# Both maximum pairs of an attention step between its second and third score

## The chip, the cores and the metric

The kernel runs on one core of a Trainium2 chip. The metric is the time of one execution in device microseconds (us), as the median of several runs. Beside the times there is the profile of one execution. The engines are TensorE (PE in the profile, its weight loads PEld), VectorE (DVE), ScalarE (ACT), GpSimd (POOL) and SyncE (SP), which issues most DMAs.

## The reference

One transformer layer on x of shape (4, 1024, 128) in float32. First a layer norm and an attention with 16 heads of 8 elements each, with rotary factors on q and k, then a layer norm and an expert layer in which each token takes one of 8 experts.

```python
x = x + _L0_attn_ref(_layernorm(x, axis=-1), L0_attn_Wq, L0_attn_Wk, L0_attn_Wv, L0_attn_Wo)
x = x + _L0_ffn_ref(_layernorm(x, axis=-1), L0_ffn_wr, L0_ffn_br, L0_ffn_w1, L0_ffn_b1, L0_ffn_w2, L0_ffn_b2)
```

The attention is a softmax over all keys, per head:

```python
scores = jnp.einsum('bhqd,bhkd->bhqk', q, k) / math.sqrt(hd)
attn = jax.nn.softmax(scores, axis=-1)
ctx = jnp.einsum('bhqk,bhkd->bhqd', attn, v)
```

The expert layer takes the expert with the largest router score, and computes `gelu(x w1 + b1) w2 + b2` with its weights.

## The kernel before

The program has four stages with a barrier between them: `project_inputs` (norm, q, k, v, and q and k cut into bf16 pieces), `attend`, `route` (output projection, second norm, router, sorting of rows by expert) and `expert_ffn`. The change lies in `attend`.

`attend` runs 16 iterations, one for each batch and group of four heads. An iteration has 16 steps: two halves of the queries (512 each) by eight tiles of 128 keys. The softmax needs the largest score of each query ahead of the exponentials, so the kernel computes all scores twice:

- **Maximum pairs** (`max_pair`, L596 to L606). Two matmuls of 56 rows each, one on rows 0 to 55 and one on rows 64 to 119 of the array, give the scores of 128 queries against 1024 keys in one of two buffers `m_ps[u % 2]`. VectorE reduces a buffer to the negated maximum (L542) and increments `m_free`. Pair u waits until the reduction of pair u - 2 has read its buffer (L601). An iteration has 32 pairs, 16 to each half; they belong to the next iteration (i + 1).
- After 16 reductions VectorE transposes the maxima (L548), GpSimd cuts them into three bf16 pieces (L517 to L524), and SyncE stores them to DRAM and loads them as three extra rows of the q stack (`store_shift`, L448 to L456). The scores of the next iteration then come out already shifted.
- **Scores** (`score_tile`, L608 to L625). One matmul of 75 rows, 128 keys by 512 queries, for one head, into one of three banks `s_ps`. Tile n waits for the exponential that last read its bank (L620). Tile 0 of an iteration waits also for its stacks and for the shift rows of the first half, tile 32 for those of the second (L612 to L617).
- **Exponentials** on ScalarE (L578), one for each score tile, into `probs[t % 2]`. Twice an iteration ScalarE copies the finished context (L568).
- **Value products** (`probs_v`, L627 to L636). Four heads, each with 9 columns of weights on its own strip of 32 columns of the array, in float32; the profile shows eight matmul records for a step. They add up over the eight key tiles of a half in `o_ps`.

TensorE's order is written out by hand in `iteration` (L638 to L650). A step t begins with the value product of tile t. Then come four scores, tiles 4t + 7 to 4t + 10 (`LEAD` is 7), so the scores run ahead of the value product, and from step 14 on they belong to the next iteration. In each step two maximum pairs, 2(t mod 8) and 2(t mod 8) + 1, stand among the scores: one behind the first (k = 0), one behind the second (k = 1). At t = 0 the first of them waits for its stacks (`max_in`). The last iteration has no pairs. Ahead of iteration 0 stand its own 32 pairs and the first seven scores (L652 to L656).

SyncE's queue in an iteration: the shift rows of the second half, then the stacks for the pairs after next (12 loads), those for the next iteration's scores (6 loads and v), the first context store, the shift rows of the first half, the second context store. Each of the engines takes its own queue in order and waits by semaphores.

Of the kernel before, what the change touches and what calls it, by code (L numbers as in the profile page):

```python
# [21 lines left out]
TILES = S // P  # L22
# [23 lines left out]
def s_bank(par, n):  # L46

    return (n + par) % SBANKS


def s_last_user(i, par, n):

    if n >= SBANKS:
        return i * (STEPS * G) + (n - SBANKS + 1)
    last = max(m for m in range(STEPS * G) if s_bank(1 - par, m) == s_bank(par, n))
    return (i - 1) * (STEPS * G) + (last + 1)
# [338 lines left out]
def attend(nc, max_q, max_k, exp_q, exp_k, v_sb, max_in, exp_in, parts_out, v_out, q_parts, k_parts, v_ones, shift_rows,  # L395
# [7 lines left out]
    with ExitStack() as ctx:  # L403
# [190 lines left out]
        @block.tensor  # L594
        def _(pe):
            def max_pair(m, par, hf, u, prev=True):  # L596

                qc, j = 4 * hf + u // G, u % G
                if prev or u >= 2:

                    pe.wait_ge(m_free, 2 * M_HALF * m + M_HALF * hf + u - 1)  # L601
                for kh in range(2):
                    rows = slice(64 * kh, 64 * kh + MAX_ROWS)
                    last = nc.tensor.matmul(m_ps[u % 2][:, kh, :], max_q[par][rows, j, qc * P:(qc + 1) * P],  # L604
                                            max_k[par][rows, j, kh * HALF:(kh + 1) * HALF], start=True, stop=True)
                last.then_inc(m_ready, 1)  # L606

            def score_tile(i, par, n):  # L608

                if n >= TILES_PER_IT:  # L610
                    i, par, n = i + 1, 1 - par, n - TILES_PER_IT
                if n == 0:  # L612

                    pe.wait_ge(exp_in[par], (i + (2 - par)) * ((EXP_LOAD + VLOAD) // 2))
                    pe.wait_ge(shift_in[0], SHIFT_LOAD * (i + 1))
                if n == TILES_PER_IT // 2:
                    pe.wait_ge(shift_in[1], SHIFT_LOAD * (i + 1))  # L617
                if not (isinstance(i, int) and i == 0 and n < SBANKS):

                    pe.wait_ge(exp_done, s_last_user(i, par, n))  # L620
                t, j = n // G, n % G
                hf, kc = t // TILES, t % TILES
                nc.tensor.matmul(s_ps[s_bank(par, n)][:], exp_k[par][0:SCORE_ROWS, j, kc * P:(kc + 1) * P],  # L623
                                 exp_q[par][0:SCORE_ROWS, j, hf * HALF:(hf + 1) * HALF],
                                 start=True, stop=True).then_inc(s_ready, 1)  # L625

            def probs_v(i, par, t, first):  # L627
                pe.wait_ge(exp_done, TILES_PER_IT * i + G * (t + 1))
                if t % TILES == 0 and not (first and t == 0):

                    pe.wait_ge(ctx_copied, 2 * i + t // TILES)
                kc = t % TILES
                for j in range(G):
                    last = nc.tensor.matmul(o_ps[j * QUAD:j * QUAD + VW, :], v_sb[par][:, kc, j, :],  # L634
                                            probs[t % 2][:, j, :], start=(kc == 0), stop=(kc == TILES - 1))
                last.then_inc(pv_done, 1)  # L636

            def iteration(i, par, first=False, last=False):  # L638
                for t in range(STEPS):
                    hf = t // TILES  # L640
                    probs_v(i, par, t, first)
                    for k in range(G):
                        n = G * t + LEAD + k
                        if not (last and n >= TILES_PER_IT):
                            score_tile(i, par, n)
                        if k < 2 and not last:
                            if t == 0 and k == 0:

                                pe.wait_ge(max_in[1 - par], (i + 2 + par) * (MAX_LOAD // 2))
                            max_pair(i + 1, 1 - par, hf, 2 * (t % TILES) + k)  # L650

            pe.wait_ge(max_in[0], MAX_LOAD)  # L652
            for u in range(2 * M_HALF):
                max_pair(0, 0, u // M_HALF, u % M_HALF, prev=u >= M_HALF)
            for n in range(LEAD):
                score_tile(0, 0, n)  # L656
            iteration(0, 0, first=True)
            with pe.Fori(0, NIT // 2 - 1) as pair:
                iteration(2 * pair + 1, 1)
                iteration(2 * pair + 2, 0)  # L660
            iteration(NIT - 1, 1, last=True)
# [660 lines left out]
```

## Time and profile before

| what | value |
|---|---|
| median of 3 runs | 1081.06 us (1080.55 to 1081.82) |
| profiled execution, its own time | 1077.89 us |
| its span | 1075.3 us |
| mean granted TensorE clock | 0.916 of full speed |
| TensorE busy | 942.2 us |
| VectorE busy | 797.0 us |
| ScalarE busy | 659.5 us |
| reductions L542 | 512, 601.9 us, mean 1220 ns |
| exponentials L578 | 1024, 577.5 us |
| score matmuls L623 | 1024, mean 389 ns |
| value product matmuls L634 | 2048, mean 596 ns |
| pair matmuls L604 | 1024, mean 401 ns |

The times of the engines lie beside each other and don't add up to the span. Matmuls are pipelined: one that lasts 0.39 us is followed by the next before it ends, so what a matmul costs is read from start to start. A row of the timeline that stands for several instructions (x2, x8) gives their busy time together. The number in brackets at its end is the idle time of the engine just before, with what ended it.

### The profile page before, as it was taken

The numbers are of one execution on the slowest core, as the hardware profiler recorded it, in microseconds if no ns is written. First come the engines' busy times: TensorE is split into PE (matmuls) and PEld (weight loads), VectorE is DVE, ScalarE is ACT, GpSimd is POOL, SyncE is SP. The second block draws the span as 40 slices with busy tenths as digits, with TensorE's granted clock in tenths as the row PEclk, the third lists the DMA queues.
The fourth block names the chain that finished last, engine by engine and source line by source line (L and its number), as shares of the span: only waits on it lengthen the run. The fifth ranks groups of instructions, "written<-read, shape, count | busy, mean of one in ns | idle before, by whom it ended". The sixth has DMA issues, their size and how long they took to land. (4 is left out here: it accounts for less than half of the span.)

```text
span 1075.3 us, 20019 instructions
## 1 busy us (share of the span) xinstructions
PE 942.2 (88%) x5185; PEld 316.0 (29%) x5186; DVE 797.0 (74%) x1174; ACT 659.5 (61%) x1212; POOL 153.2 (14%) x274
## 2 busy tenths in 40 slices
PE   3635899999999999999999999999997577549996
PEld 2310122222222222222222222222212466426664
DVE  7829788888888888888888888888840456636664
ACT  2320588888888888888888888888886111023331
POOL 4540000000000000000000000000000133314443
PEclk9765799999999999999999999999999566569999
DMA  3554223141331413314133141331430943132221
GB/s 108 185 194 131 69 63 104 49 130 50 90 102 49 129 48 92 101 50 129 49 92 99 51 129 48 92 97 53 129 104 26 340 125 121 39 92 74 69 66 35
DMA packets 62172, 102.24 MB, mean 95 GB/s; under 512 B 19914, under 2 KB 40781, under 8 KB 55904
## 3 DMA queue, kind: packets, MB, share of 16 engines
q1 hardware_dynamic: 58752, 95.06, 31.0%
q0 software_dynamic: 2816, 6.32, 1.6%
q10 hardware_dynamic: 576, 0.53, 0.2%
q8 instruction: 13, 0.21, 0.1%
q14 instruction: 15, 0.12, 0.0%
HBM read 76.55 MB, written 25.84 MB: 95 GB/s over the span
## 5 line engine op out<-in xcount | busy, mean ns | idle before, releaser
L542 DVE TENSOR_REDUCE neg_max<-m_ps 128x1 f32<-128x1024 f32 x512 | 601.9, 1220 | 102.6 <-PE m_ps L604 101.1
L578 ACT ACTIVATE probs<-s_ps 128x512 f32<-128x512 f32 x1024 | 577.5, 599 | 158.5 <-PE s_ps L623 138.4
L623 PE MATMUL s_ps<-exp_q,exp_k 75*128 75x512 bf16 x1024 | 353.1, 389 | 3.6 <-ACT probs L578 3.6
L634 PE MATMUL o_ps<-probs,v_sb 128*9 128x512 f32 x2048 | 268.6, 596 | 0.9 <-ACT probs L578 0.7
L604 PE MATMUL m_ps<-max_k,max_q 56*128 56x512 bf16 x1024 | 206.8, 401 | 30.0 <-DVE neg_max L542 16.4
L623 PEld LDWEIGHTS s_ps<-exp_q,exp_k 75*128 75x128 bf16 x1024 | 78.2, 97 | 343.1 <-ACT probs L578 286.1
L517 POOL TENSOR_TENSOR neg_pieces<-neg_t,zero_row 128x32 bf16<-128x32 f32 x32 | 8.0, 250 | 676.5 <-DVE neg_t L548 676.5
L604 PEld LDWEIGHTS m_ps<-max_k,max_q 56*128 56x128 bf16 x1024 | 49.5, 93 | 154.7 <-DVE neg_max L542 86.0
L634 PEld LDWEIGHTS o_ps<-probs,v_sb 128*9 128x9 f32 x2048 | 30.4, 88 | 106.6 <-ACT probs L578 90.5
L1174 DVE TENSOR_TENSOR pre<-h_ps,b_sb 128x512 f32<-128x512 f32 x40 | 27.7, 692 | 45.5 <-PE h_ps L1228 45.5
L1207 ACT COPY x_t<-xt_ps 128x128 f32<-128x128 f32 x40 | 10.6, 265 | 71.6 <-PE xt_ps L1236 71.6
L1228 PE MATMUL h_ps<-w_sb,x_t 128*128 x80 | 46.4, 663 | 8.1 <-issue 5.6
L1157 POOL DMA_INDIRECT out<-final,row_res x40 | 39.9, 998 | 21.0 <-POOL gate_pool L1154 16.6
L1254 PE MATMUL y_ps<-w_sb,hid_t 128*128 x320 | 42.5, 276 | 0.3 <-issue 0.2
L381 PE MATMUL qk_ps<-xn_t,wqk_sb 128*128 128x512 f32 x32 | 24.7, 943 | 16.7 <-ACT xn_t L347 16.7
L1254 PEld LDWEIGHTS y_ps<-w_sb,hid_t 128*128 128x128 f32 x320 | 38.9, 192 | 0.7 <-issue 0.7
L1214 ACT ACTIVATE hid<-pre 128x512 f32<-128x512 f32 x40 | 25.2, 630 | 21.7 <-DVE pre L1174 21.7
L974 PE MATMUL ct_ps<-ident_sb,raw 128*128 128x128 f32 x128 | 25.9, 388 | 13.0 <-DMA raw<-ctx_raw 9.4
L798 POOL DMA_INDIRECT sorted_rows<-rows,slot x32 | 31.2, 976 | 9.0 <-issue 8.1
L974 PEld LDWEIGHTS ct_ps<-ident_sb,raw 128*128 128x128 f32 x128 | 24.8, 213 | 14.3 <-DMA raw<-ctx_raw 9.7
L811 DVE CAST before_sb<-before_f 128x256 bf16<-128x256 f32 x1 | 0.3, 294 | 38.3 <-PEq L403 38.3
L1182 DVE COPY hid_t<-ht_ps 128x512 f32<-128x512 f32 x40 | 27.3, 681 | 0.3 <-PE ht_ps L1244 0.3
(117 smaller groups left out, 479.1 us busy)
## 6 DMA issues: line engine op xcount, KB each, us to landing
max_q<-q_parts SPq DMA_DIRECT2D x68, 192.0 KB
max_k<-k_parts SPq DMA_DIRECT2D x68, 192.0 KB
exp_q<-q_parts SPq DMA_DIRECT2D x48, 192.0 KB
exp_k<-k_parts SPq DMA_DIRECT2D x48, 192.0 KB
ctx_raw<-ctx_sb SPq DMA_DIRECT2D x32, 256.0 KB, 3.1
raw<-ctx_raw SPq DMA_DIRECT2D x8, 1024.0 KB, 5.9
q_parts<-qk_pieces SPq DMA_DIRECT2D x4, 768.0 KB, 3.5
k_parts<-qk_pieces SPq DMA_DIRECT2D x4, 768.0 KB, 3.6
```

Source lines behind the costliest of these rows:

```text
L542: nc.vector.tensor_reduce(neg_max[:, hf, col:col + 1], m_ps[u % 2][:], mybir.AxisListType.XY, ALU.max, negate=True).then_inc(m_free, 1)
L578: nc.scalar.activation(probs[t % 2][:, j, :], s_ps[s_bank(par, n)][:], ACT.Exp, scale=QK_SCALE).then_inc(exp_done, 1)
L604: last = nc.tensor.matmul(m_ps[u % 2][:, kh, :], max_q[par][rows, j, qc * P:(qc + 1) * P], max_k[par][rows, j, kh * HALF:(kh + 1) * HALF], ...
L623: nc.tensor.matmul(s_ps[s_bank(par, n)][:], exp_k[par][0:SCORE_ROWS, j, kc * P:(kc + 1) * P], exp_q[par][0:SCORE_ROWS, j, hf * HALF:(hf + ...
L634: last = nc.tensor.matmul(o_ps[j * QUAD:j * QUAD + VW, :], v_sb[par][:, kc, j, :], probs[t % 2][:, j, :], start=(kc == 0), stop=(kc == TIL ...
L798: nc.gpsimd.indirect_dma_start(sorted_rows, bass.IndirectOffsetOnAxis(ap=slot[h][:, c:c + 1], axis=0), rows[h][:, c, :], None).then_inc(se ...
L974: last = nc.tensor.transpose(ct_ps[:, c * NG + g, :], raw[h][:, g, c * P:(c + 1) * P], ident_sb[:])
L1157: nc.gpsimd.indirect_dma_start(out, bass.IndirectOffsetOnAxis(ap=token, axis=0), final[p][:], None, bounds_check=B * S - 1, oob_is_err=Fal ...
L1174: nc.vector.tensor_tensor(pre[p % 2][:], h_ps[p % 2][:], b1_sb[:, bass.ds(e, 1), :].rearrange("p o f -> p (o f)"), ALU.add).then_inc(pre_r ...
L1182: nc.vector.tensor_copy(hid_t[p % 2][:], ht_ps[p % 2][:]).then_inc(ht_copied, 1)
L1228: nc.tensor.matmul(h_ps[p % 2][:], x_t[p][:], w1_sb[:, bass.ds(e, 1), :].rearrange("p o f -> p (o f)"), start=True, stop=True).then_inc(h_ ...
L1254: last = nc.tensor.matmul(y_ps[p % 2][:, 0:D], hid_t[p % 2][:, f, :], w2_sb[:, bass.ds(e, 1), f, :].rearrange("p o d -> p (o d)"), start=( ...
```

## The change

In each step, the first pair moves from behind the first score to behind the second, and stands there right ahead of the second pair. The order value product, score, pair, score, pair, score, score becomes value product, score, score, pair, pair, score, score. The wait for the maximum stacks at t = 0 moves with the first pair. The instructions, their operands and their semaphore values stay.

```diff
--- before.py
+++ after.py
@@ -643,11 +643,12 @@
                         n = G * t + LEAD + k
                         if not (last and n >= TILES_PER_IT):
                             score_tile(i, par, n)
-                        if k < 2 and not last:
-                            if t == 0 and k == 0:
+                        if k == 1 and not last:
+                            if t == 0:
 
                                 pe.wait_ge(max_in[1 - par], (i + 2 + par) * (MAX_LOAD // 2))
-                            max_pair(i + 1, 1 - par, hf, 2 * (t % TILES) + k)
+                            for u in range(2):
+                                max_pair(i + 1, 1 - par, hf, 2 * (t % TILES) + u)
 
             pe.wait_ge(max_in[0], MAX_LOAD)
             for u in range(2 * M_HALF):
```

## Rows read from the trace of the kernel before

**Rows 1.** The page: busy time by engine, and the group of reductions.
```profile
PE 942.2 (88%) x5185; PEld 316.0 (29%) x5186; DVE 797.0 (74%) x1174; ACT 659.5 (61%) x1212; POOL 153.2 (14%) x274
...
L542 DVE TENSOR_REDUCE neg_max<-m_ps 128x1 f32<-128x1024 f32 x512 | 601.9, 1220 | 102.6 <-PE m_ps L604 101.1
```

**Rows 2.** Stretches: busy time of each engine, instruction counts, clock, DMA share.
```profile
400.00:500.00 100.00, 100.00 (x572) 22.07 (x575) 84.75 (x77) 82.59 (x148) 3.96 (x16) 1.00 0.33 88
```

**Rows 3.** Timeline of one step: start, duration (us), engine, line, operation [idle before].
```profile
506.28 0.39 PE L623 MATMUL s_ps<-exp_q,exp_k 75*128 75x512 bf16 x1
...
506.60 0.39 PE L604 MATMUL m_ps<-max_k,max_q 56*128 56x512 bf16 x2
...
506.70 2.37 ACT L578 ACTIVATE probs<-s_ps 128x512 f32<-128x512 f32 x4 [0.43 <-PE s_ps L623]
...
506.92 0.39 PE L623 MATMUL s_ps<-exp_q,exp_k 75*128 75x512 bf16 x1
...
507.03 2.36 DVE L542 TENSOR_REDUCE neg_max<-m_ps 128x1 f32<-128x1024 f32 x2 [0.45 <-PE m_ps L604]
...
507.24 0.39 PE L604 MATMUL m_ps<-max_k,max_q 56*128 56x512 bf16 x2
...
507.56 0.61 PE L623 MATMUL s_ps<-exp_q,exp_k 75*128 75x512 bf16 x2
...
508.10 1.05 PE L634 MATMUL o_ps<-probs,v_sb 128*9 128x512 f32 x8
...
509.08 0.39 PE L623 MATMUL s_ps<-exp_q,exp_k 75*128 75x512 bf16 x1
...
537.11 0.39 PE L623 MATMUL s_ps<-exp_q,exp_k 75*128 75x512 bf16 x1
```

**Rows 4.** Timeline of the last iteration, which has no pairs.
```profile
799.35 0.82 PE L623 MATMUL s_ps<-exp_q,exp_k 75*128 75x512 bf16 x3
...
799.77 2.06 ACT L578 ACTIVATE probs<-s_ps 128x512 f32<-128x512 f32 x4 [0.31 <-PE s_ps L623]
...
800.42 0.39 PE L623 MATMUL s_ps<-exp_q,exp_k 75*128 75x512 bf16 x1 [0.26 <-ACT probs L578]
```

**Rows 5.** Timeline of the start of the attention stage.
```profile
78.28 0.16 PEld L604 LDWEIGHTS m_ps<-max_k,max_q 56*128 56x128 bf16 x4 [13.80 <-issue]
...
78.31 1.04 PE L604 MATMUL m_ps<-max_k,max_q 56*128 56x512 bf16 x4 [13.64 <-PEq L190]
...
79.03 10.28 DVE L542 TENSOR_REDUCE neg_max<-m_ps 128x1 f32<-128x1024 f32 x9
...
80.32 0.61 PE L604 MATMUL m_ps<-max_k,max_q 56*128 56x512 bf16 x2 [0.97 <-DVE neg_max L542]
```

**Rows 6.** Timeline at the ends of halves and at a context copy.
```profile
97.26 0.21 DVE L548 STREAM_TRANSPOSE neg_t<-neg_max 128x32 f32<-128x32 f32 x1
...
97.40 13.63 DVE L542 TENSOR_REDUCE neg_max<-m_ps 128x1 f32<-128x1024 f32 x12
...
498.62 2.36 DVE L542 TENSOR_REDUCE neg_max<-m_ps 128x1 f32<-128x1024 f32 x2 [0.45 <-PE m_ps L604]
...
501.11 0.21 DVE L548 STREAM_TRANSPOSE neg_t<-neg_max 128x32 f32<-128x32 f32 x1
...
521.21 0.58 ACT L568 COPY ctx_sb<-o_ps 128x512 f32<-128x512 f32 x1
...
523.44 0.21 DVE L548 STREAM_TRANSPOSE neg_t<-neg_max 128x32 f32<-128x32 f32 x1
...
523.85 2.36 DVE L542 TENSOR_REDUCE neg_max<-m_ps 128x1 f32<-128x1024 f32 x2 [0.20 <-PE m_ps L604]
```

**Rows 7.** An iteration's first score, its last load, and the stretch after it.
```profile
478.24 0.39 PE L623 MATMUL s_ps<-exp_q,exp_k 75*128 75x512 bf16 x1
...
510.60 0.28 SPq L455 DMA_DIRECT2D exp_q<-shift_rows  x1
...
512.00:520.00 8.00, 8.00 (x48) 1.75 (x47) 6.66 (x7) 6.55 (x12) 0.00 (x0) 1.00 0.00 0
```

## The prediction

> **What bounds the kernel now.** I read the page's shares first, then the stretches of the attention stage, then one step of it instruction by instruction, and last its two ends. TensorE is busy 942.2 us, 88% of the span, VectorE 74%, ScalarE 61% [rows 1]. A stretch of the attention stage says it more sharply: TensorE busy 100.00 of 100 us, granted clock 1.00, VectorE 85, ScalarE 83 [rows 2]. Busy all the time doesn't mean streaming all the time, so the timeline has to say what TensorE's 100 us consist of. The chain of waits reaches only over the expert layers and tells nothing of this stage.
>
> One attention step, start to start, on TensorE [rows 3]: score to pair 506.28 to 506.60, pair to score to 506.92, score to pair to 507.24, pair to two scores to 507.56, these two to the value product 508.10, the value product to the next score 509.08. So four changes cost 0.32 us each, the two scores together 0.54, and the value product 0.98. From 506.28 to 537.11 lie eleven steps, 30.83 us, or 2.803 us a step.
>
> How long does one score take when another score follows? The last iteration has three in a row: duration 0.82 for three against 0.39 for one, so (0.82 - 0.39)/2 = 0.215 us from start to start [rows 4]. 0.54 is then 0.215 + 0.325. Every change between kinds of matmul (score on the whole array, pair on two halves of its rows, value product on four strips of its columns) costs 0.322 - 0.214 = 0.108 us more than a repetition. There are six changes in a step: value product to score, score to pair, pair to score, score to pair, pair to score, score to value product. These gaps lie inside what the page calls busy, and nothing else limits the step: ScalarE idles 0.43 us and VectorE 0.45 us in it, both waiting for TensorE [rows 3].
>
> **What the change does to TensorE's order.** Value product, score, pair, score, pair, score, score becomes value product, score, score, pair, pair, score, score. No instruction is added, no DMA is touched, and no wait value alters; the wait for the maximum stacks at t = 0 still stands ahead of the first pair. Two of the six changes go, if pair to pair is a repetition like score to score. The bare order, start to start, is then 0.214 (score, score) + 0.322 (to pair) + 0.214 (pair, pair) + 0.322 (to score) + 0.214 (score, score) + 0.322 (to value product) + 0.977 = 2.585 us.
>
> **Is pair to pair a repetition?** Only the start of the stage shows it, where matmuls run at a slower pace. The first two pairs need no wait and stand as four matmuls of 1.04 us; a single pair there lasts 0.61 [rows 5]. The second started 1.04 - 0.61 = 0.43 us after the first, which is 2 x 0.215: what a repetition costs at half the pace, with nothing for a change. So I take 0.214; the dear end is 0.322, as between different kinds. The page "TensorE: Matmul & The Clock Gate" of the Trainium skill, in its part on row and column tiling ("The mechanism"), says that a weight load overlaps a running matmul only when it goes to other row groups; both pairs load the same two, so by it the second pair's loads wait and the dear end would hold. This case's start speaks against it: the four loads from 78.28 on took 0.16 us together and were over at 78.44, 0.3 us before the second pair began at 78.74 [rows 5]. It is the first rival below.
>
> **What is late next: VectorE's reductions.** Pair 1 of a step writes the buffer that the second reduction of the step before reads, and waits for its end. Today that wait is over early: this reduction ends at 507.03 + 2.36 = 509.39, and the next pair 1 starts 2.80 after the one at 507.24, at 510.04 [rows 3]. After the change pair 1 wants to start 0.214 us behind pair 0. The terms: pair 0 to the first reduction's start is 0.43 us (506.60 to 507.03), both reductions 2.36 us [rows 3]. From a reduction's end to the pair that waits for it: the first one of the stage starts at 79.03, lasts 1.22, ends at 80.25, and the third pair starts at 80.32, so 0.07 us [rows 1, 5]. The second reduction thus lets pair 1 go at 0.43 + 2.36 + 0.07 = 2.86 us after pair 0 of the step before; the bare order brings it at 2.585 + 0.214 = 2.80. It is late by 0.06, and since a delay in one step moves pair 0 of the next one as well, the period comes from the round over two steps: reduction's end to pair 1 0.07, pair 1 to score 0.322, to score 0.214, to value product 0.322, to score 0.977, to score 0.214, to pair 0 0.322, to the reduction 0.43, both reductions 2.36. The sum is 5.231, or 2.616 us a step. This is 0.03 above the bare order; I take 2.616. If the wait costs nothing it is 2.585; with 0.05 for the wait, as from an exponential's end to its score (799.77 + 0.60 to 800.42 [rows 4]), 2.606; with 0.15, 2.656.
>
> **ScalarE.** It takes its first tile of a step 0.43 us after the first score (506.28, 506.70) and follows every 0.49 us, one lasting 0.60: three gaps and one duration, 2.06 us for four [rows 4]. So 2.06 fits in 2.616. Scores reuse a bank of three. The last score of a step waits for the exponential that starts with the first: 0.43 + 0.60 + 0.05 = 1.08 after the first score, and stands in the new order at 0.214 + 0.322 + 0.214 + 0.322 + 0.214 = 1.29. The second score, 0.43 earlier than now, needs an exponential of the step before, at most 2.06 + 0.43 - 2.616 before this step's first score: over. In the two steps of an iteration with the context copy, the value product waits for the copy's end. The copy follows the first exponential by 0.49 and lasts 0.58 [rows 6], so its end lets the value product go at 0.43 + 0.49 + 0.58 + 0.05 = 1.55 us after the first score, and it would come at 1.61 or later: it just fits.
>
> **VectorE at a half's end.** The transpose stands between two reductions. Once it started 0.13 us after the last reduction's end (498.62 + 2.36 = 500.98, then 501.11), and when reductions waited behind it the next started 0.14 after it (97.26, 97.40) [rows 6]. In the new order the last reduction ends 2.79 - 2.616 = 0.17 after pair 0, so the next can start at 0.17 + 0.13 + 0.14 = 0.44 against 0.43: nothing. At the loop's turn the nearest row is 523.44 to 523.85 with the pair as its cover; if those 0.41 us were all needed, the slip is 0.17 + 0.03 + 0.41 - 0.43 = 0.18 us once an iteration, at most 15 x 0.18 = 2.7 us. I take zero, as at 97.40, and keep 2.7 for the range.
>
> **Transfers.** They run by their own time and don't get faster. Step 14 opens the next iteration's scores and needs its stacks and the shift rows. In the iteration whose first score is at 478.24, the shift rows' own load, the last of its loads, is issued at 510.60, and from 512 to 520 no DMA moves [rows 7]: all has landed 512 - 478.24 = 33.8 us after the iteration's first score. The score that needs it stands at 14 x 2.803 + 0.21 = 39.5 now and at 14 x 2.616 + 0.21 = 36.8 after the change. The slack falls from 5.7 to 3.0 us and is not used up.
>
> **The sum.** Pairs run in 15 of 16 iterations: of 512 reductions [rows 1] 32 belong to the pairs ahead of the first iteration, which leaves 480, two a step, 240 steps. Each gains 2.803 - 2.616 = 0.187, together 44.9 us. The last iteration, which has no pairs, the projection, the routing and the experts stay. The profiled execution took 1077.89 us, 2.6 more than its span: 1077.89 - 44.9 = 1033.0. The median of the runs, 1081.06, is 3.2 above that execution, so I forecast 1036.
>
> **Rivals.** (a) The second pair's load is not hidden: pair to pair 0.322, only one change saved. Then pair 1 comes at 2.693 + 0.322, past the 2.86 that VectorE needs, and the step is 2.693: 240 x 0.110 = 26.4 us, 1055. For it: no row at full pace, and in the new order the second pair carries a wait that the first two didn't. Against it: rows 5, and scores that carry waits and still follow each other at 0.215. (b) Slower: the wait of pair 1 on VectorE. TensorE takes its queue in order, so both last scores, the value product and the next step stand behind it, and VectorE then waits for them in turn. The round costs half of what is added to its 0.07; from 0.07 + 2 x (2.803 - 2.616) = 0.44 us between reduction's end and pair on, it is slower than before. With 0.50, 2.831 a step, 240 x 0.028 = 6.7 us, 1088. The 0.07 and 0.05 rows speak against so long a time. (c) The gain is taken back at step 14: if stacks or shift rows land 5.7 us later than now, each iteration lasts what it does today: 1081. The issues show no sign of it, only a slack cut in half. That the order isn't what it says can't well be: both pairs sit in one branch behind the second score.
>
> **Chances.** Forecast 0.76; (a) 0.12, (b) 0.04, (c) 0.04; 0.04 for a mixture, say a few tenths of a microsecond each time the order meets a late buffer, between 1045 and 1070. The forecast's own range is 2.585 to 2.656 a step with up to 2.7 us at the turns: 240 steps gain 240 x 0.218 = 52.3 at best and 240 x 0.147 = 35.3 less 2.7 = 32.6 at worst, which gives 1029 to 1048. Taking in (a) gives 1028 to 1056, which leaves out little more than a tenth. A change of over 0.2%, 2.2 us, is about what a measurement here can tell from none: faster 0.92, same 0.04, slower 0.04.
>
> **What would show it.** In the new timeline a step of about 2.62 us; two scores of 0.60 together, then the two pairs, four matmuls, at about 0.60 to 0.63 together, and the next score 0.32 + 0.21 to 0.24 behind the first pair. VectorE idle about 0.26 us a step instead of 0.45 and ScalarE about 0.25. Four pair matmuls that last 0.71 would mean (a); pair 1 starting far over 0.24 behind pair 0, (b); a TensorE gap in step 14, (c). I am wrong altogether if the step stays at 2.80: then the 0.108 us isn't bound to the change of kind.

## The result and the profile after

| | before | after |
|---|---|---|
| median | 1080.8 us (1078.05 to 1081.82, 4 runs) | 1035.17 us (1032.42 to 1039.08, 4 runs) |
| ratio, 95% interval | | 0.9584 [0.9546, 0.9623] |
| span of the profiled execution | 1075.3 us | 1030.7 us |

The change takes 4.2% off; 1036 was forecast. The page after, which answers to [rows 1]: shares by engine, then the reductions, scores and pairs (busy us, mean ns of one, idle before them and its cause).

```profile
PE 898.4 (87%) x5185; PEld 297.0 (29%) x5186; DVE 795.6 (77%) x1174; ACT 635.9 (62%) x1212; POOL 153.5 (15%) x274
...
L542 DVE TENSOR_REDUCE neg_max<-m_ps 128x1 f32<-128x1024 f32 x512 | 601.6, 1219 | 59.9 <-PE m_ps L604 58.8
...
L623 PE MATMUL s_ps<-exp_q,exp_k 75*128 75x512 bf16 x1024 | 311.7, 386 | 3.6 <-ACT probs L578 3.6
...
L604 PE MATMUL m_ps<-max_k,max_q 56*128 56x512 bf16 x1024 | 170.9, 398 | 30.2 <-DVE neg_max L542 16.4
```

TensorE issues the same number of matmuls and is busy 43.8 us less. A shorter busy time with the same work shows that part of what the page called busy was not streaming. VectorE's reductions take what they took, and its idle time before them falls from 102.6 to 59.9 us. The share of TensorE's time goes from 88% to 87%: this number alone would have hidden both the problem and the gain.

Two steps of the changed kernel follow, TensorE, its weight loads, ScalarE and VectorE, to be read against [rows 3]. A row for several instructions runs from the start of the first to the end of the last, with the short gaps between them; it is not their busy time alone, as was said ahead of the rows.

```profile
475.41 0.60 PE L623 MATMUL s_ps<-exp_q,exp_k 75*128 75x512 bf16 x2
475.94 0.31 PEld L604 LDWEIGHTS m_ps<-max_k,max_q 56*128 56x128 bf16 x4 [0.42 <-issue]
475.95 0.61 PE L604 MATMUL m_ps<-max_k,max_q 56*128 56x512 bf16 x4
...
476.49 0.61 PE L623 MATMUL s_ps<-exp_q,exp_k 75*128 75x512 bf16 x2
...
477.02 1.04 PE L634 MATMUL o_ps<-probs,v_sb 128*9 128x512 f32 x8
...
478.00 0.61 PE L623 MATMUL s_ps<-exp_q,exp_k 75*128 75x512 bf16 x2
478.43 2.20 ACT L578 ACTIVATE probs<-s_ps 128x512 f32<-128x512 f32 x4 [0.43 <-PE s_ps L623]
478.54 0.10 PEld L604 LDWEIGHTS m_ps<-max_k,max_q 56*128 56x128 bf16 x2 [0.42 <-issue]
478.54 0.64 PE L604 MATMUL m_ps<-max_k,max_q 56*128 56x512 bf16 x4
478.79 0.10 PEld L604 LDWEIGHTS m_ps<-max_k,max_q 56*128 56x128 bf16 x2 [0.16 <-DVE neg_max L542]
478.97 2.35 DVE L542 TENSOR_REDUCE neg_max<-m_ps 128x1 f32<-128x1024 f32 x2 [0.24 <-PE m_ps L604]
479.11 0.60 PE L623 MATMUL s_ps<-exp_q,exp_k 75*128 75x512 bf16 x2
479.65 1.04 PE L634 MATMUL o_ps<-probs,v_sb 128*9 128x512 f32 x8
480.63 0.61 PE L623 MATMUL s_ps<-exp_q,exp_k 75*128 75x512 bf16 x2
```

Both pairs now take 0.61 us, one repetition (0.61 - 0.39 = 0.22) behind the other. The steps alternate: 475.41 to 478.00 is 2.59, 478.00 to 480.63 is 2.63. In the longer one the second pair's loads come late, at 478.79, with VectorE named as what released them, and the pairs take 0.64. In the shorter one they are late too, but in time. The row of 0.31 us at 475.94 holds them, and a window that leaves out the first pair's loads shows them alone, 0.21 us behind the first pair's matmuls:

```profile
476.16 0.10 PEld L604 LDWEIGHTS m_ps<-max_k,max_q 56*128 56x128 bf16 x2
```

The wait costs nothing there and about 0.03 us in the next step. This is the round over two steps.

VectorE's timeline at the ends of two halves answers to [rows 6]:

```profile
455.12 0.21 DVE L548 STREAM_TRANSPOSE neg_t<-neg_max 128x32 f32<-128x32 f32 x1
455.51 4.79 DVE L542 TENSOR_REDUCE neg_max<-m_ps 128x1 f32<-128x1024 f32 x4 [0.18 <-PE m_ps L604]
...
476.24 0.21 DVE L548 STREAM_TRANSPOSE neg_t<-neg_max 128x32 f32<-128x32 f32 x1
476.38 2.36 DVE L542 TENSOR_REDUCE neg_max<-m_ps 128x1 f32<-128x1024 f32 x2
```

At 476.24, in the middle of VectorE's loop, the next reduction starts 0.14 us after the transpose. At 455.12, where the loop turns, it takes 0.39, although the pair for it had started at 454.92 and was ready at about 455.35. TensorE pays in the step after, where the pairs take 0.80 instead of 0.61 to 0.64:

```profile
454.92 0.61 PE L604 MATMUL m_ps<-max_k,max_q 56*128 56x512 bf16 x4
...
456.00 1.05 PE L634 MATMUL o_ps<-probs,v_sb 128*9 128x512 f32 x8
456.97 0.60 PE L623 MATMUL s_ps<-exp_q,exp_k 75*128 75x512 bf16 x2
457.51 0.80 PE L604 MATMUL m_ps<-max_k,max_q 56*128 56x512 bf16 x4
458.24 0.61 PE L623 MATMUL s_ps<-exp_q,exp_k 75*128 75x512 bf16 x2
458.78 1.04 PE L634 MATMUL o_ps<-probs,v_sb 128*9 128x512 f32 x8
```

456.00 to 458.78 is a step of 2.78 us. Fourteen such steps stand in the trace, one at each turn of VectorE's loop; they last 2.68 to 2.82 us, eleven of them 2.75 to 2.78. Between two of them fifteen steps last 39.12 us (458.78 to 497.90), 2.608 each.

### The profile page after: what moved, and what is told of

Same layout as the page of the kernel before. It is cut to its first block and busy times, and to the rows that moved or that the text cites. A ratio compares the mean times of both kernels' runs of the same rounds, so it can differ in the third digit from the quotient of the medians.

```text
span 1030.7 us, 20019 instructions
## 1 busy us (share of the span) xinstructions
PE 898.4 (87%) x5185; PEld 297.0 (29%) x5186; DVE 795.6 (77%) x1174; ACT 635.9 (62%) x1212; POOL 153.5 (15%) x274
## 5 line engine op out<-in xcount | busy, mean ns | idle before, releaser
L542 DVE TENSOR_REDUCE neg_max<-m_ps 128x1 f32<-128x1024 f32 x512 | 601.6, 1219 | 59.9 <-PE m_ps L604 58.8
L578 ACT ACTIVATE probs<-s_ps 128x512 f32<-128x512 f32 x1024 | 553.9, 597 | 137.6 <-PE s_ps L623 132.9
L623 PE MATMUL s_ps<-exp_q,exp_k 75*128 75x512 bf16 x1024 | 311.7, 386 | 3.6 <-ACT probs L578 3.6
L604 PE MATMUL m_ps<-max_k,max_q 56*128 56x512 bf16 x1024 | 170.9, 398 | 30.2 <-DVE neg_max L542 16.4
L623 PEld LDWEIGHTS s_ps<-exp_q,exp_k 75*128 75x128 bf16 x1024 | 60.3, 97 | 291.0 <-ACT probs L578 288.9
L355 ACT COPY v_stage<-v_ps 128x128 f32<-128x128 f32 x32 | 5.8, 304 | 36.4 <-PE v_ps L387 23.0
```

What stands on the lines that cost most here:

```text
L542: nc.vector.tensor_reduce(neg_max[:, hf, col:col + 1], m_ps[u % 2][:], mybir.AxisListType.XY, ALU.max, negate=True).then_inc(m_free, 1)
L578: nc.scalar.activation(probs[t % 2][:, j, :], s_ps[s_bank(par, n)][:], ACT.Exp, scale=QK_SCALE).then_inc(exp_done, 1)
```

## The experiments

Two theories were to be told apart. Mine: a change between kinds of matmul costs 0.108 us, a repetition nothing, so the count of changes gives the step, with the round over VectorE and the three score banks as further bounds. The rival: the gain comes from where scores and pairs stand, or from standing together for another reason than their kind. The diffs below are of the branch in `iteration` unless they say otherwise. Step times are from start to start of the value products in each trace.

| kernel | order behind the value product | changes | step, us | ratio to before |
|---|---|---|---|---|
| before | s p s p s s | 6 | 2.803 | 1 |
| e1 | s p s s p s | 6 | 2.80 | 1.0006 [0.9983, 1.003] |
| e10 | p s p s s s | 5 | 2.70 | 0.9811 [0.9764, 0.9857] |
| changed | s s p p s s | 4 | 2.608 | 0.9584 [0.9546, 0.9623] |
| changed, again (e11) | s s p p s s | 4 | 2.61 | 0.9574 [0.9538, 0.961] |
| e2 | s p p s s s | 4 | 2.61 | 0.9584 [0.9538, 0.963] |
| e3 | s s s p p s | 4 | 2.61 | 0.9623 [0.9579, 0.9666] |
| e4 | p p s s s s | 3 | 2.915 | 1.0293 [1.0245, 1.0342] |

**e1, six changes with two scores together.**

```diff
-                        if k < 2 and not last:
+                        if k in (0, 2) and not last:
...
-                            max_pair(i + 1, 1 - par, hf, 2 * (t % TILES) + k)
+                            max_pair(i + 1, 1 - par, hf, 2 * (t % TILES) + k // 2)
```

> The kernel before with its second pair one score later: score, pair, score, score, pair, score. Two scores now stand together, as in the changed kernel, but there are still six changes between kinds of matmul in a step. My theory (each change costs 0.108 us, repetitions nothing) expects 2.80 us a step and the time of the kernel before, ratio 0.998 to 1.002. The rival that the gain comes from where pairs and scores stand, the second score reaching ScalarE sooner, expects a good part of the gain, a step of 2.61 to 2.70 us and a ratio of 0.958 to 0.98.

The step is 2.80 and the time that of before. Another place for the pairs, with as many changes, brings nothing. (Seven steps of the trace last 3.02; they are explained at e3.)

**e2 and e3, both pairs together elsewhere.**

```diff
-                        if k == 1 and not last:
+                        if k == 0 and not last:
```

(and `k == 2` for e3.)

> The changed kernel with both pairs together behind the first score: score, pair, pair, score, score, score. Four changes, as in the changed kernel. My theory expects its step, 2.61 us, and its ratio to before, 0.958 (0.954 to 0.963): the round over VectorE has the same terms. The rival that the place matters expects another step: a second score 0.64 us later should then cost some tenths of a microsecond a step, up to 2.80.

> The changed kernel with both pairs together behind the third score: score, score, score, pair, pair, score. Four changes again. My theory expects 2.61 us a step and the ratio of the changed kernel, 0.958 (0.954 to 0.963). The rival of the place expects another step than between two and two scores.

e2 agrees with the changed kernel: same alternation of 2.59 and 2.63, same ratio. e3 has the same steps, but its ratio is 0.4% higher than forecast, still inside the interval that I gave it with a median at its edge. Its trace names the cause: seven steps of 3.24 us, one in each second iteration. In them a third score, the second of the next iteration, stands 1.08 us behind the first instead of 0.43 and waits for ScalarE. The code says why: the bank is `(n + par) % SBANKS`, so when par goes from 1 to 0 the next iteration's first score takes the bank used two tiles before, not three, and one place less is free. 7 x 0.63 = 4.4 us is 0.4%. The kernel before and the changed one have both pairs between the first score and the third, and hide it. With one pair there it is hidden in part: the same seven steps are 0.22 us longer than the others in e1 (3.02) and e10 (2.92), 1.5 us in all. Where the kernels keep four changes, that is the one way seen in which the place matters.

**e10, five changes.** The first pair moves ahead of the scores (with the wait for its stacks), the second behind the first score.

```diff
+                    if not last:
...
+                        max_pair(i + 1, 1 - par, hf, 2 * (t % TILES))
                     for k in range(G):
...
-                        if k < 2 and not last:
...
+                        if k == 0 and not last:
+                            max_pair(i + 1, 1 - par, hf, 2 * (t % TILES) + 1)
```

> A dose between before and after: pair, score, pair, score, score, score behind the value product, which makes five changes of kind in a step. My theory expects 2.803 less 0.108, 2.69 to 2.70 us. The fourth score stands 1.07 us behind the first, just where its bank comes free (1.08). The value product stands 1.39 us behind the first score, and in the two steps of an iteration with the context copy it waits until 1.55, 30 x 0.16 = 4.8 us. So 240 x 0.105 less 4.8, 20 us, a ratio of 0.981. A theory in which the gain needs the pairs together expects no gain here, 1.00.

2.70 us and 0.9811. The pairs stand apart here, and half of the gain came all the same, less the context copies, most of whose steps last 2.85, as expected. Eight of the thirty last about 2.96, which was not expected: there the value product starts some 0.15 us behind the copy's end instead of 0.05. Seven of the eight stand where TensorE's own loop turns or ends.

**e4, three changes.** Both pairs, with the wait, between the value product and the loop over k.

```diff
+                    if not last:
...
+                        for u in range(2):
+                            max_pair(i + 1, 1 - par, hf, 2 * (t % TILES) + u)
                     for k in range(G):
...
-                        if k < 2 and not last:
...
-                            max_pair(i + 1, 1 - par, hf, 2 * (t % TILES) + k)
```

> Both pairs right behind the value product, then four scores in a row: only three changes. If changes alone counted, the step would be 2.585 less 0.108, 2.48 us, held by the round over VectorE at 2.56, a ratio of 0.946. My theory has the three score banks besides: the fourth score waits for the exponential of the first, 0.43 + 0.60 + 0.05 = 1.08 us behind it instead of 0.64. Then the step is 0.977 + 0.214 + 0.322 + 1.08 + 0.322 = 2.915 us, 0.112 above before, and the time 27 us longer, a ratio of 1.025.

Slower than before although it has the fewest changes. The timeline of a step with the context copy shows both bounds:

```profile
401.26 0.82 PE L623 MATMUL s_ps<-exp_q,exp_k 75*128 75x512 bf16 x3
401.68 0.60 ACT L578 ACTIVATE probs<-s_ps 128x512 f32<-128x512 f32 x1 [0.96 <-PE s_ps L623]
402.18 0.58 ACT L568 COPY ctx_sb<-o_ps 128x512 f32<-128x512 f32 x1
...
402.34 0.39 PE L623 MATMUL s_ps<-exp_q,exp_k 75*128 75x512 bf16 x1 [0.26 <-ACT probs L578]
...
402.81 0.12 PEld L634 LDWEIGHTS o_ps<-probs,v_sb 128*9 128x9 f32 x8 [0.38 <-ACT ctx_sb L568]
```

The fourth score starts at 402.34, 1.08 behind the first, when its bank is free. The value product waits until 402.81 for the copy: 1.55 behind the first score. My expectation had the first bound and forgot the second. Thirty steps with 0.16 us are 4.8 us, and 27 + 5 = 32 us is the measured ratio of 1.029 instead of 1.025. The steps of the trace add up to a little more, 34 us: seven of 3.13, as in e1, and the copies at the loop's ends, as in e10, were left out too.

**e7 and e8, pairs of the same kind as scores.** In `max_pair`, for the pairs inside the steps:

```diff
+                    q, k = max_q[par], max_k[par]
+                    if scores:
+                        rows = slice(0, PRODUCTS)
+                        q, k = exp_k[1 - par], exp_q[1 - par]
...
```

> The kernel before in its own order, with the pair matmuls inside the steps reading 72 rows of the score stacks instead of 56 rows of the maximum stacks, so that pairs and scores are one kind (the whole array) and a pair's two matmuls follow each other instead of running side by side. The maxima are then those of other products; the number of instructions stays. My theory expects no cost between score and pair: 0.977 + 7 x 0.214 + 0.322 = 2.797 us a step, ratio 0.999. The rival that taking turns itself costs, by other operands, waits and banks, whatever the kind, expects 4 x 0.108 more, 3.23 us a step and a ratio of 1.095.

> The same one-kind pairs in the changed order, both between two and two scores. If the cost belongs to the change of kind, order no longer matters: 2.797 us a step, the time of the one-kind kernel in the old order, ratio 0.999. If taking turns costs 0.108 each time whatever the kind, this order is 2 x 0.108 a step faster than the old one, 240 x 0.216 = 52 us.

e7, ratio 1.002 [1.0005, 1.0036], 2.817 us a step:

```profile
401.52 0.39 PE L627 MATMUL s_ps<-exp_q,exp_k 75*128 75x512 bf16 x1
401.74 0.60 PE L608 MATMUL m_ps<-exp_q,exp_k 72*128 72x512 bf16 x2
...
402.18 0.38 PE L627 MATMUL s_ps<-exp_q,exp_k 75*128 75x512 bf16 x1
...
402.40 0.60 PE L608 MATMUL m_ps<-exp_q,exp_k 72*128 72x512 bf16 x2
...
402.83 0.59 PE L627 MATMUL s_ps<-exp_q,exp_k 75*128 75x512 bf16 x2
```

Score to pair 0.22, pair (two matmuls) to score 0.44, score to pair 0.22: no 0.108 anywhere between scores and pairs, with operands, banks and waits taking turns as before. e8, in the changed order, has 1.0023 [1.0004, 1.0043] and 2.813 us a step: with one kind the order is worth 0.004 us, against 0.195 with two. This is the cleanest of the readings: what the change saves belongs to the change of kind. The page "TensorEngine Tiling (Array Packing)" of the Trainium skill, under "Key Properties", states that changing the tiling mode, not just the tile, drains the engine. The traces here agree in that a change costs time, 0.108 us between a score and a pair; no row shows a drain as such.

Another reading would be that the weight load can't be prepared across the change. Part of it is in the traces: across a change the load starts only when its own matmul does (475.94 and 475.95), while inside a kind it can start right behind the start of the matmul before (e5 below). But late loads alone aren't dear. The second pair's loads at 476.16 start 0.01 us ahead of its own matmuls, and yet the score behind the pairs starts 0.54 us behind the first pair (475.95 to 476.49), just as in e5 below, where the same loads are 0.21 us ahead (441.75 to 442.29). What holds loads and matmul back at a change isn't shown.

**e5 and e6, half the reduction.**

```diff
-                    nc.vector.tensor_reduce(neg_max[:, hf, col:col + 1], m_ps[u % 2][:], mybir.AxisListType.XY, ALU.max,
+                    nc.vector.tensor_reduce(neg_max[:, hf, col:col + 1], m_ps[u % 2][:, 0, :], AX_X, ALU.max,
```

> The changed kernel with each reduction reading only the first bank of its pair, half of the keys, so that the maximum is that of 512 keys; nothing else is left out. It takes VectorE out of the round. My theory (bare order 2.585 us, 0.03 of it waited for VectorE) expects every step at 2.585, none of them with a second pair that waits, and 240 x 0.025 = 6 us less than the changed kernel, a ratio of 0.952 to before. The rival that VectorE doesn't hold the changed kernel expects no difference to it, 0.958. If VectorE held much more than 0.03, the step would fall below 2.585.

> The same half reduction in the kernel before, as the control: TensorE alone sets its step, so both theories expect 2.80 us a step and a ratio of 1.000 (0.998 to 1.002). A gain here would mean that VectorE already held the kernel before.

e5 0.9481 [0.9452, 0.951], e6 0.9954 [0.9933, 0.9975]. The control wasn't neutral: I had left out the 32 pairs ahead of the first iteration, where VectorE sets the pace. The first value product starts at 111.78 us in e6 and 112.44 in e5, against 117.19 before and 117.04 in the changed kernel, about 5 us. In the steps e6 is at 2.80, as forecast. In e5 each step lasts 2.59 (441.21 to 456.75 for six, 15.54 us), alternation and the steps of 2.78 are gone, and from the third value product to the last it needs 652.4 us against 658.8 in the changed kernel. So VectorE costs the changed kernel 6.4 us, in two parts: the round, and the loop's turn. The pairs of e5, where nothing waits for VectorE, stand in two rows:

```profile
441.75 0.11 PEld L604 LDWEIGHTS m_ps<-max_k,max_q 56*128 56x128 bf16 x4 [0.42 <-issue]
441.75 0.60 PE L604 MATMUL m_ps<-max_k,max_q 56*128 56x512 bf16 x4
```

All four loads are over after 0.11 us, ahead of the second pair's matmuls.

**e9, no turn.**

```diff
-            with dve.Fori(1, NIT) as m:
+            for m in range(1, NIT):
```

> The changed kernel with VectorE's loop over the iterations written out, so that its queue has no turn; its instructions and waits stay. In the changed kernel's trace every sixteenth step lasts 2.78 instead of 2.61 us, and there the reduction behind the transpose starts 0.39 us after it instead of 0.14. If the loop's turn is the cause, these steps come down to 2.61 and 14 x 0.17 = 2.4 us go, 0.23%, a ratio to before of 0.956 where the changed kernel has 0.958. If the transpose itself or another engine's loop is the cause, the steps of 2.78 stay.

> The changed kernel once more, beside the one without the loop's turn on the same chip. A ratio to before of 0.958 (0.954 to 0.962), with the steps of 2.78 us as in its first trace; should the run without the turn be faster than this one by less than 0.1%, the turn is not what these steps cost.

VectorE's timeline of e9 where the changed kernel had its turn:

```profile
453.61 2.36 DVE L542 TENSOR_REDUCE neg_max<-m_ps 128x1 f32<-128x1024 f32 x2 [0.24 <-PE m_ps L604]
456.00 0.21 DVE L548 STREAM_TRANSPOSE neg_t<-neg_max 128x32 f32<-128x32 f32 x1
456.24 2.35 DVE L542 TENSOR_REDUCE neg_max<-m_ps 128x1 f32<-128x1024 f32 x2
```

The reduction starts 0.24 behind the transpose instead of 0.39, and 2.63 behind the one of the step before: the pair's rhythm sets it again. The regular steps of 2.78 are gone. One of 2.73 (242.72 to 245.45) and one of 2.67 are left, and the changed kernel has both as well (2.73 and 2.69 at the same places): there the value product waits for the context copy, at a turn of TensorE's own loop.

```profile
244.62 0.58 ACT L568 COPY ctx_sb<-o_ps 128x512 f32<-128x512 f32 x1
...
245.45 0.12 PEld L634 LDWEIGHTS o_ps<-probs,v_sb 128*9 128x9 f32 x8 [0.53 <-ACT ctx_sb L568]
```

From the third value product to the last e9 needs 656.9 us, e11 658.8: 1.9 us less. The times don't show it: medians 1034.26 and 1034.96 us, ratios 0.9565 [0.953, 0.96] and 0.9574 [0.9538, 0.961]. By the letter of what I had written ahead, less than 0.1% between them, the turn would be acquitted. That line was drawn finer than the runs measure, and the first two steps of the profiled executions alone, where the clock rises (granted 0.54 of full speed in the changed kernel from 117 to 120 us, 0.50 in e9), differ by 1.6 us. The traces settle that the turn causes the long steps; that writing it out makes the kernel faster is not shown.

## Why the prediction was right, point by point

- **What bounds the kernel.** Right: the gaps inside TensorE's busy time. Six changes at 0.108 us stood in the step, two went. e1, e10 and the changed kernel give 6, 5 and 4 changes: 2.80, 2.70, 2.61.
- **Pair to pair is a repetition.** Right: 0.22 us at full pace. At half of it [rows 5] pointed the same way, though the 0.43 read there is too long: a window that ends at 78.69 already holds a matmul of the second pair, so it came 0.38 behind the first. Rival (a) had 0.32 and 1055 us. The rule on weight loads to the same row groups, from the page "TensorE: Matmul & The Clock Gate" of the Trainium skill, isn't borne out for two pairs in a row: in e5 all four loads take 0.11 us beside the first pair's matmuls (441.75). In the changed kernel the second pair's loads do come late, at 476.16, but they wait for the reduction, and the pair isn't held up.
- **VectorE's round.** Right in kind and nearly in size: 2.616 forecast, 2.608 measured, the alternation of 2.59 and 2.63 seen, and gone in e5. The terms of the sum were read to 0.01 us each, and the handover of 0.07 was a little too much: 2 x 2.608 is 0.015 less than 5.231, which leaves about 0.055. Rival (b) needed 0.44 there.
- **VectorE at the loop's turn.** The mis-sized term. I took zero, after the row at 97.40 in the middle of a loop, and kept 2.7 us for the range. The dear end was the true one: 0.39 us from transpose to reduction, and 14 longer steps, most of them by 0.17, 2.2 us in all. In [rows 6] the 0.41 at 523.44 was an upper bound with a cover; the cover went and nearly all of it turned out to be needed.
- **Why the total met all the same.** 240 x (2.803 - 2.608) = 46.8, less 2.2 at the turns and 0.2 in two steps with a copy, is 44.4 us; the span fell by 44.6, the medians by 45.6; 44.9 was forecast. Small misses of opposite sign, 1.9 us on one side and 2.4 on the other, cancelled. That the total met to half a microsecond is luck; that it met to a few isn't.
- **ScalarE.** The waits were nearly right. The exponentials never held TensorE in the steps with pairs (the 3.6 us of the page lie behind them, in the last iteration), and the copy's end at 1.55 us just fitted, but for the two steps of 2.73 and 2.69; it binds in e4 and e10. Wrong was the sign I gave for it, an idle time of about 0.25 us: it is still 0.43, and four exponentials take 2.20 from start to end instead of 2.37. I had subtracted today's 2.37 from the new step, though part of it was gaps between exponentials; I had myself put four without gaps at 2.06.
- **Transfers.** Right: the last load of the iteration that starts at 454.38 is issued at 486.45, nothing moves from 488 on, and the score that needs it starts at about 491.3. The slack is 3.3 us (3.0 forecast), so rival (c) had no place.

## What to carry to other kernels

Where an engine is at 100% busy, read its timeline from start to start: what a step costs beyond its repetitions is overhead that an order can remove. On TensorE, group matmuls of one shape on the array, but count what the grouping makes late: here four scores in a row beyond three banks cost more (e4) than a third saved change gives. When an order closes up, look again at each stall that was hidden before, and take its price from the row where it happens, the turn of a loop above all, and not from its smoother neighbour.

## What the runs showed that I had not expected

- At the turn of VectorE's loop the reduction behind the transpose starts 0.39 us after it, against 0.14 in the middle of the loop. A quarter of a microsecond is the price of the turn. With the loop written out the reduction starts 0.24 us behind the transpose, where the pair sets its start, so at least 0.15 of it is gone.
- Operands, waits and banks that take turns cost nothing: scores and one-kind pairs that take turns follow each other at 0.22 us, in either order, so that a pair run as two full matmuls (e7, 2.817 us a step) costs nearly nothing more than the pair run side by side between four changes (2.803).
- A rotation of three banks that shifts with the iteration's parity leaves one place less at every second turn of the iterations: 0.63 us each time in e3, 0.22 in e1 and e10, hidden in the orders before and after.
- Weight loads that start only 0.01 us ahead of their matmuls cost nothing by themselves (476.16); what costs is the change of kind.
